# A mixture-of-experts block in macaron form on one core: mixers and routing issued by quads, and the router on raw rows

## The edit

- `x` is loaded by quads; the zero fill of the slots reads rows of 2048 bytes instead of 512, and the second group of `x` is loaded behind the first fill.
- The router transposes the raw rows (`xT`) with its weights centred once (`centre_router`), and `choose` multiplies the logits by `rstd`. Low halves are found after slots, quad by quad, and the scatter goes by quads.
- The last input channel of each projection carries the bias, so the evictions of `conv` and `v` are plain copies or SiLU on ScalarE; the bias of the output projection is added to the residual.
- The scan matrices `T`, `U`, `V` and `chunk_decay` are built by VectorE within run 0, not by ScalarE before it. The scale of the second weights is bounded by a sum of magnitudes on ScalarE, not by a maximum on VectorE.
- Mixers and routing are issued by quads on all engines, with work of the other group between. Two more PSUM banks serve the units.
- Statistics of the gathered rows of runs 0 and 2 are taken within the tiles of runs 1 and 3, and the end of run 3 is in four parts.

```diff
+        banks += [y[:, :] for y in y_ps]
...
             sp.wait_ge(zeros_ready, 1)
             zero_slots(0)
+            for k in range(QUADS):
+                load_x(1, k)
...
-                pool.wait_ge(halves_ready, r + 1)
                 pool.wait_ge(slots_ready, r + 1)
-                for k in picks:
-                    for j in range(STEPS):
-                        pool.indirect_dma_start(
...
+                for quad in range(QUADS):
+                    pool.wait_ge(halves_ready, QUADS * r + quad + 1)
+                    for k in range(2):
+                        for j in range(4 * quad, 4 * quad + 4):
+                            pool.indirect_dma_start(
...
@@ ScalarE @@
-            ssm_matrices()
             weights_hi()
...
-            chunk_decays()
...
+            for k in range(QUADS):
+                copy_turned("aT", 0, k)
+            silu_gates(0, 0)
+            silu_gates(0, 1)
+            silu_gates(0, 2)
+            copy_conv(0, 1)
+            silu_gates(0, 3)
...
+            wait_unit(act, ("o", 0, 3))
+            apply_norm(("a", 1), 1, 2)
+            copy_turned("aT", 1, 0)
+            copy_turned("aT", 1, 1)
+            apply_norm(("a", 1), 3)
...
+            apply_norm(("x", 2), 0)
+            split_high(2, 0)
+            copy_conv(1, 1)
+            silu_gates(1, 3)
...
@@ TensorE @@
+            def finish_mixer(g):
+
+                r = GROUPS + g
+                turn_gated(g, 0)
+                turn_gated(g, 1)
+                project(g, 0)
+                turn_gated(g, 2)
+                project(g, 1)
+                turn_gated(g, 3)
+                project(g, 2)
+                turn_resid(r, 0)
+                project(g, 3)
+                turn_resid(r, 1)
+                logits(r, 0)
...
@@ VectorE @@
+            def build_mats(i):
+
+                by_channel = lambda dst, c: dst[:, :, :].rearrange("p g (t c) -> p g t c", c=CPG)[:, :, :, c]
+                pairs = ((T, mT[:, :, :]), (U, mU[:, :, :]), (V, mV[:, :, 0:CHUNK]))
+                if i == 0:
+                    dve.wait_ge(ssm_back, 16 * 3 * CHUNK)
+                if i < 3 * CPG // 2:
+                    for n in (2 * i, 2 * i + 1):
+                        dst, src = pairs[n // CPG]
+                        c = n % CPG
+                        nc.vector.tensor_scalar(by_channel(dst, c), src, same_c[:, c:c + 1], None, ALU.mult)
...
+                    if r == 0 and i >= 1:
+                        build_mats(i - 1)
...
-            statistics(("c", 1, 0), LN_EPS_FFN)
-            scan_states(0)
-            gate_outputs(0)
-            combine(("c", 1, 0))
-            statistics(("a", 1), LN_EPS_BLOCK)
-            add_mixed(0)
-            statistics(("x", 2), LN_EPS_BLOCK)
-            take_conv(1)
-            split_rows(2)
...
+            add_mixed(0, 0)
+            measure(("x", 2), 0)
+            add_mixed(0, 1)
+            measure(("x", 2), 1)
+            apply_norm(("c", 1), 0)
+            scale_rows(("c", 1), 0, 1)
+            add_rows(1, 0, 1)
+            measure(("a", 1), 0, 1)
...
+            measure(("x", 2), 3)
+            find_norm(("x", 2), LN_EPS_BLOCK)
+            split_ones(2)
             choose(2)
+            split_low(2, 0, 1)
+            place_slots(2)
+            split_low(2, 2, 3)
+            place_owners(2)
+            add_out_bias(1)
+            for k in range(QUADS):
+                scan_states(1, k)
+            for k in range(QUADS):
+                gate_outputs(1, k)
+            for k in range(QUADS):
+                add_mixed(1, k)
+                measure(("x", 3), k)
...
+            for k in range(QUADS):
+                collect(3, [k])
+                measure(("c", 3), k)
+                find_norm(("c", 3, k), LN_EPS_FFN)
+                apply_norm(("c", 3, k), k)
+                scale_rows(("c", 3, k), k)
+                add_rows(1, k)
                 dve.sem_inc(x_final, 1)
```

More of the change, by code:

```diff
@@ L58 @@
 EXPONENT_BITS = 0x7F800000
+norms = [("x", 0), ("x", 1), ("c", 0), ("a", 0), ("c", 1), ("a", 1), ("x", 2), ("x", 3), ("c", 2)]
+norms += [("c", 3, k) for k in range(QUADS)]
+NORMS = len(norms)
 Tile = namedtuple("Tile", "n half half_laps slot slot_laps")
@@ L202, in build @@
         S1, INV1, S2, INV2, SH, INVH, INVY = (scales[:, k:k + 1] for k in range(7))
-        x_in = [sem(f"x_in{g}") for g in range(GROUPS)]
+        x_in = [[sem(f"x_in{g}_{k}") for k in range(QUADS)] for g in range(GROUPS)]
+        centred = sem("centred")
         small_in = sem("small_in")
@@ L319, in wait_normed @@
[L319 to L325, removed]
+        VECTOR_NORMED = [(("x", 0), 0), (("x", 0), 1)]
+        VECTOR_NORMED += [(("c", 0), 0), (("c", 0), 1), (("a", 0), 0), (("a", 0), 1), (("c", 1), 0), (("a", 1), 0)]
@@ L327, in wait_gathered, with norm_width, wait_normed @@
+        def norm_steps(key):
+            return slice(4 * key[2], 4 * key[2] + 4) if len(key) == 3 else slice(0, STEPS)
+        def norm_width(key):
+            return D - 1 if key[0] == "a" else D
+        def wait_normed(eng, key, quad):
+            for signal, order in ((normed_v, VECTOR_NORMED), (normed_s, SCALAR_NORMED)):
+                if (key, quad) in order:
+                    eng.wait_ge(signal, order.index((key, quad)) + 1)
         def wait_gathered(eng, g, times, quads=range(QUADS)):
@@ L443, in _ @@
                         store_tile(r, i - LAG)
-            stores = [(g, part) for g in range(GROUPS) for part in final_parts(GROUPS + g)]
+            stores = [(0, slice(0, STEPS))] + [(1, slice(4 * k, 4 * k + 4)) for k in range(QUADS)]
             for n, (g, at) in enumerate(stores):
@@ L565, in _, with copy_turned @@
             act.dma_start(w2_in, W2T_in).then_inc(ffn_in, 16)
-            def copy_turned(kind, g, k, last_reader):
-                if k == 0 and last_reader is not None:
-                    wait_unit(act, last_reader)
+            def copy_turned(kind, g, k):
                 key = (kind, g, k)
@@ L595, in apply_norm @@
                     for j in range(4 * quad, 4 * quad + 4):
[L596 to L606, removed]
+                        ins = nc.scalar.activation(xn[:, g, j, 0:width], src[:, g, j, 0:width], ACT.Identity,
+                                                   bias=shift[:, n, j:j + 1], scale=rstd[:, n, j:j + 1])
@@ new lines, in apply_norm, with split_high, turn_rows @@
+                    ins.then_inc(normed_s, 1)
+            def split_high(r, *quads):
+                g = r % GROUPS
+                for quad in quads:
+                    wait_normed(act, ("x", r), quad)
+                    at = slice(4 * quad, 4 * quad + 4)
+                    nc.scalar.activation(halves[:, g, at, 0:D - 1], xn[:, g, at, 0:D - 1], ACT.Copy)\
+                        .then_inc(highs_ready, 1)
+            def turn_rows(r, k):
+                key = ("xT", r, k)
+                wait_unit(act, key)
+                freed(nc.scalar.activation(routed[:, 4 * k:4 * k + 4, :], bank(key), ACT.Copy), key)
@@ L701, in _ @@
-            turn_rows(2)
-            silu_gates(1)
-            silu_conv(1)
+            for k in range(QUADS):
[5 more added lines that the diff above has]
+            silu_gates(0, 3)
+            copy_conv(0, 2)
+            copy_conv(0, 0)
+            copy_conv(0, 3)
+            for k in range(QUADS):
+                silu_conv(0, k)
+            for k in range(QUADS):
+                copy_turned("yT", 0, k)
@@ L704, in _ @@
+            copy_conv(1, 3)
+            for k in range(QUADS):
+                silu_conv(1, k)
+            for k in range(QUADS):
+                copy_turned("yT", 1, k)
+            wait_unit(act, ("logits", 2))
+            for k in range(QUADS):
+                turn_rows(3, k)
+            apply_norm(("x", 3), 0, 1, 2, 3)
+            split_high(3, 0, 1, 2, 3)
             exp_gap(2)
-            turn_gated(1)
-            apply_norm(("x", 3))
-            turn_rows(3)
             exp_gap(3)
@@ L761, in wait_all_emptied @@
             def wait_all_emptied(last):
-                for n in range(aux_index[last] + 1 - BANKS, aux_index[last] + 1):
+                for n in range(max(aux_index[last] + 1 - BANKS, 0), aux_index[last] + 1):
                     wait_emptied(pe, aux[n])
@@ L891, in _, with conv @@
-            pe.wait_ge(pool_const, 1)
+            def conv(g, k):
+                key = ("conv", g, k)
+                wait_bank(pe, key)
+                evicted(pe, "aT", g, sorted({(k - 1) % QUADS, k, (k + 1) % QUADS}))
+                for i in range(4):
+                    j = 4 * k + i
+                    for tap in range(3):
+                        ins = nc.tensor.matmul(bank(key)[:, i * D:(i + 1) * D], turned[:, j + tap, :], projT[:, tap, :],
+                                               start=(tap == 0), stop=(tap == 2))
+                ins.then_inc(aux_full, 1)
@@ new lines, in gate_product, with turn_conv @@
+            def gate_product(g, k):
```

(156 more changed lines are left out.)

658 lines of the change are left out of this document (309 added, 349 removed).

## What the kernel has to compute

```
x = x + 0.5 * ffn(layernorm(x))
x = x + mixer(layernorm(x))
x = x + 0.5 * ffn(layernorm(x))

def mixer(x):                      # along each sequence
    x1 = x @ w1_w.T + w1_b
    x_conv = silu(depthwise_conv3(x1, conv_w))
    h[t] = h[t-1] * sigmoid(A) + x_conv[t][..., None] * B_ssm      # 16 states a channel
    x_ssm[t] = einsum('bcs,cs->bc', h[t], C_ssm) + D_ssm * x_conv[t]
    v = silu(x @ v1_w.T + v1_b)
    return x_ssm * v @ w2_w.T + w2_b

def ffn(x):                        # 8 experts, 512 hidden, the best 2 of each token
    vals, idx = top_k(x @ Wr.T + br, 2);  w = softmax(vals)
    out = sum over e of (weight of e) * (gelu(x @ W1[e].T + b1[e]) @ W2[e].T + b2[e])
    return layernorm(out + x) * ln_w + ln_b
```

## The kernel as it stood

| what | value |
|---|---|
| three executions | median 772.5 us (771.74 to 776.76) |
| the profiled execution | 771.83 us, span 769.4 us |
| granted TensorE clock, mean | 0.734 of full speed |
| busy share of the span | PE 56%, DVE 54%, ACT 40%, POOL 35% |
| PE busy, 330 to 360, 400 to 440, 440 to 480, 480 to 500 us | 22.28, 27.67, 15.80, 11.17 us |
| DVE busy, the same stretches | 16.19, 23.34, 2.76, 13.35 us |
| longest waits of ACT, DVE on "remote" | 26.7, 25.8 us |
| chain that ended last | PE 44%, issue 24%, DVE 11%, POOL 7%, DMA 6%, another core or an unknown queue 5%, ACT 3% |

### Its profile

One profiled execution on the slowest core, in us unless ns is written; L12 is line 12 of the kernel. 1 busy time (PEld: TensorE's weight loads), 2 busy tenths in 40 slices (PEclk: granted clock), 3 DMA queues, 4 the chain that ended last, 5 costly groups with the idle time before them and its releaser, 6 DMA issues.

```text
span 769.4 us, 12934 instructions
## 1 busy us (share of the span) xinstructions
PE 429.9 (56%) x4155; PEld 368.3 (48%) x4155; DVE 418.3 (54%) x1047; ACT 307.2 (40%) x391; POOL 271.7 (35%) x300
## 2 busy tenths in 40 slices
PE   2250324998617980387998408546299851897000
PEld 1250203997406970276797305434199730797000
DVE  6798502865304879319888101664066530487665
ACT  3069313886315861305343001234088630585100
POOL 3178773001770007710002760037600177000771
PEclk9555655999757995588898755568599975799555
DMA  8857212344322431100000110014135441242221
GB/s 330 291 112 213 79 58 55 96 101 102 88 57 56 105 71 47 55 14 2 1 1 12 51 55 21 0 34 92 52 80 103 94 90 55 60 98 76 99 67 53
DMA packets 104399, 60.18 MB, mean 78 GB/s; under 512 B 63121, under 2 KB 98962, under 8 KB 103442
## 3 DMA queue, kind: packets, MB, share of 16 engines
q1 hardware_dynamic: 95570, 36.27, 19.5%
q0 software_dynamic: 8192, 16.79, 7.3%
q10 hardware_dynamic: 576, 6.29, 1.9%
HBM read 18.40 MB, written 28.87 MB: 61 GB/s over the span
## 4 chain that ended last, share of the span: by engine, by line
PE 44%; issue 24%; DVE 11%; POOL 7%; DMA 6%; another core or an unknown queue 5%; ACT 3%; SPq 0%; DVEq 0%; ACTq 0%
PE y_ps L796 6%; PE y_ps L798 5%; PE y_ps L800 5%; PE z_ps L779 5%; PE z_ps L781 5%; PE z_ps L780 5%; POOL slot_x L500 5%; DMA slot_x<-tile_y 4%; PE z_ps L828 2%; POOL stage L516 2%; PE z_ps L886 2%; PE z_ps L721 2%; DVE xn L1181 1%; PE z_ps L883 1%
## 5 line engine op out<-in xcount | busy, mean ns | idle before, releaser
L516 POOL DMA_INDIRECT stage<-slot_y,slots x128 | 129.2, 1009 | 276.1 <-issue 153.1
L500 POOL DMA_INDIRECT slot_x<-halves,slots x128 | 134.9, 1054 | 198.0 <-DVE slots L1063 141.2
L639 ACT ACTIVATE hid<-z_ps,scales 128x1024 f32<-128x1024 f32 x92 | 102.4, 1113 | 168.0 <-remote 132.7
L1139 DVE SCALAR_TENSOR_TENSOR turned<-hid,scales,turned 128x1024 f16<-128x1024 f32 x46 | 59.1, 1286 | 65.9 <-ACT turned L643 61.9
L1139 DVE SCALAR_TENSOR_TENSOR split_buf<-hid,scales,split_buf 128x1024 f16<-128x1024 f32 x46 | 59.1, 1286 | 65.6 <-ACT split_buf L643 58.7
L1148 DVE SCALAR_TENSOR_TENSOR tile_y<-y_ps,scales,vec 128x256 f32<-128x256 f32 x92 | 43.7, 478 | 82.8 <-remote 74.9
L796 PE MATMUL y_ps<-W2T,turned 128*128 x368 | 67.8, 225 | 16.3 <-issue 11.8
L800 PE MATMUL y_ps<-W2T,split_buf 128*128 x368 | 66.8, 223 | 14.1 <-issue 14.1
L796 PE MATMUL y_ps<-W2T,split_buf 128*128 x368 | 67.1, 223 | 12.5 <-issue 9.0
L798 PE MATMUL y_ps<-W2T,split_buf 128*128 x368 | 66.8, 223 | 12.1 <-issue 12.1
L798 PE MATMUL y_ps<-W2T,turned 128*128 x368 | 67.4, 224 | 10.3 <-issue 10.3
(11 more groups left out here) (216 smaller groups left out, 999.4 us busy)
## 6 DMA issues: line engine op xcount, KB each, us to landing
slot_y<-tile_y SPq DMA_DIRECT2D x92, 128.0 KB
slot_x<-tile_y SPq DMA_DIRECT2D x2, 2944.0 KB, 30.2
resid<-in_x SPq DMA_DIRECT2D x2, 1024.0 KB, 5.9
stage<-in_W1T ACTq DMA_DIRECT2D x1, 2048.0 KB, 10.1
stage<-in_W2T ACTq DMA_DIRECT2D x1, 2048.0 KB, 18.4
slot_x<-halves,slots POOLq DMA_INDIRECT x128
stage<-slot_y,slots POOLq DMA_INDIRECT x128
T<-in_W_last ACTq DMA_DIRECT2D x1, 1024.0 KB, 12.4
```

Source lines behind the costliest of these rows:

```text
L500: pool.indirect_dma_start(out=slot_x[g], in_=halves[:, g, j, :], in_offset=None, out_offset=bass.IndirectOffsetOnAxis(ap=slots[:, g, k, j: ...
L516: pool.indirect_dma_start(out=stage[:, g, k, j, :], out_offset=None, in_=slot_y[g], in_offset=bass.IndirectOffsetOnAxis(ap=slots[:, g, k, ...
L639: nc.scalar.activation(hid[:, half], z_ps[half][:, :, :], ACT.Gelu, scale=INV1).then_inc(gelu_done, 1)
L1139: nc.vector.scalar_tensor_tensor(hid_lo[tile.slot], hid[:, half], SH, hid_hi[tile.slot], ALU.mult, ALU.subtract).then_inc(h_ready, 1)
```

## Timing with the edit

Run time went down by 4.9%.

The changed kernel took 741.14 us (median of ten executions, 730.47 to 750.46); the kernel before took 775.71 us in as many (766.05 to 779.04). The ratio is 0.9505, 95% interval [0.9446, 0.9564]. The ratio leaves out executions marked as slow, so it is not the quotient of the two medians (0.955). The profiled execution took 742.11 us.

What follows compares the result with a forecast made beforehand. The prediction saw no engine full between run 1 and run 2, held by a serial order of mixers and routings and by standstills under gathers or scatters. Sum: 772 - 35 - 5 - 3 = 729 us, range 700 to 760.

Steps and rivals of the forecast that it cites:

- The middle: Between run 1 and run 2, 230 us with no tile computed: 35 us shorter.
- an earlier scatter of run 2: Between run 1 and run 2: the scatter begins 25 us earlier than 418.11 us.
- the tail behind it: From the end of the scatter of run 2 to the GELU table load at 512.73 us, about 50 us: loses 10 us.
- 23.00 us of TensorE from 286.55 us: Between run 1 and run 2: TensorE stands still, no operand missing, while GpSimd issues gathers or scatters; expected to stay.
- VectorE's wait of 25.29 us before 461.15: Between run 1 and run 2: VectorE stands still until the scatter begun at 418.11 us is through; expected to stay.
- The start: Zero fill of 30.22 us releases the first scatter; longer source rows and earlier slots start it about 5 us earlier.
- the tiles would follow the scatter: At the kernel's start: expert tiles begin earlier along with the first scatter, which starts about 5 us earlier.
- The end: Last collected rows, 754.81 to 765.05 us, plus final addition and store: statistics of four steps save about 3 us.
- The likeliest case of 729: Whole kernel: 729 us, with chance 0.88 for faster by over 1%.
- The way to 781 us: Whole kernel: more standstills and extra VectorE work eat the gains, about 781 us; slower by over 1% had chance 0.05.
- third wait like that of 25 us: In the slower case: another standstill of 25 us, like VectorE's under a scatter, falls on the chain.
- VectorE's extra work there, feared at 20 us: In the slower case: VectorE's extra work in run 0 costs 20 us more; otherwise scan matrices fit its gaps.

Runs made afterwards that it cites:

- run 0: Not a follow-up: expert tiles of group 0 in the first layer; runs 0 and 1 up to gather took 199.7 us before, 199.4 after.
- run 3: Not a follow-up: expert tiles of group 1 in the second layer; runs 2 and 3 up to gather took 198.1 us before, 195.9 after.
- run 2: Not a follow-up: expert tiles of group 0 in the second layer; the stretch before its first GELU took 223.9 us before, 188.3 after.
- run 1: Not a follow-up: expert tiles of group 1 in the first layer; its gather begins the stretch between the layers' expert runs.

## Review

### Why the time lay in the range and the parts of the gain did not

**The main cause.** The gain was made between the expert runs of the first and the second layer. That stretch became 35.6 us shorter (223.9 to 188.3 us), more than the whole span did (29.4 us), and the largest part that can be named is the router on raw rows. With statistics taken quad by quad, and transposes that need no normalised row, the choice of experts follows the last addition of a mixer after 9.2 and 4.8 us, before after 18.7 and 15.5: 20.2 us in two routings. With the routing of run 3 alone put back on normalised rows the way was 18.8 us, and the stretch between the runs 10.7 us longer (200.9 us against 190.2 in a kernel that has its end in two parts and is otherwise as changed). For the routing of run 2 the share is read from the trace, not tested. The convolutions and gates that ScalarE evicts come next: given back to VectorE they delayed the scatter of run 2 by 8 to 9 us and made the stretch 9.6 us longer (199.8 us). A third part is the bias of the output projection: its products took TensorE 13.7 us in the two mixers before. With them put back the ratio to the kernel before was 0.985, the nearest to 1 of the six kernels tried (0.982 with the evictions given back, with intervals that overlap); as its one trace is of its longest execution (782.59 us), no share of the 35.6 us is shown for the bias. The first scan of mixer 0 came 16.9 us earlier after the start of gather 1 (the gather of run 1) in the changed kernel's trace; of that no part is shown to belong to one edit, and kernels with the same code up to there differ by 6.6 us at this point.

**The middle, forecast 35 us, came out at 35.6.** That the sum fits is luck: both of its terms were off, and the errors cancelled. I gave 25 us to an earlier scatter of run 2 and 10 to the tail behind it. Counted from gather 1 the scatter came 15.6 us earlier (128.0 to 112.4), and from its start to the first GELU of run 2 the way fell by 20.0 (95.9 to 75.9). So the scatter's 25 us were 9 too many, and the tail of "about 50 us" that "loses 10" was 54.5 us from the scatter's end to the load of the GELU table and lost 21.4. From the scatter's start, 7.0 us were won up to mixer 1's last gate output, 4.8 to its last addition, where products of the bias had stood ahead of the projections with 2.07 us a quad, and 10.7 to the choice of experts; 2.6 were lost behind it.

**A standstill that was none.** The forecast took 23.00 us of TensorE from 286.55 us, which the chain of waits called "issue", for time with no operand missing. It was the opposite. In the trace of the kernel before, the timeline of VectorE and TensorE has:

```profile
308.31 2.17 DVE L987 TENSOR_SCALAR xn<-resid,rstd,shift 128x128 f32<-128x128 f32 x8
...
309.55 2.74 PE L721 MATMUL z_ps<-ident,xn 128*128 128x128 f32 x11 [23.00 <-issue]
```

VectorE worked without a pause from 287.03 us on statistics, normalisation and residual of group 0, and the first transposes began when it had normalised the first rows. "issue" says that the profile shows no releaser, not that there is none; here TensorE had no normalised row to transpose. The changed kernel has the same wait, 18.82 us.

**The real standstill.** That VectorE's wait of 25.29 us before 461.15 belonged to the scatter of run 2 was right, and so was that it would stay: 17.52 us after the change. With that scatter held back until mixer 1 was done it vanished. It is on the chain that ends last, as the forecast had it: in the changed kernel the chain holds 7.11 and 18.46 us of it, the scatter is through 34.3 us ahead of the first GELU of run 2, and that GELU follows the choice of experts of run 3's routing by 15 to 16.5 us, there and in five of the six kernels tried. Held back, the scatter took the standstill's place on the chain, and the stretch between the runs was 10.3 us longer. What the kernel would take with the scatter in its place and no standstill no run shows.

**The start, forecast 5 us shorter, was 3.0 longer.** The first scatter began 1.2 us earlier, not 5 (34.12 to 32.89 us): the zero fill was through at 30.4 us instead of 33.8, and then the scatter waited for the low halves of the rows from VectorE. The scales of the weights were ready at 51.3 us instead of 67.4. Then VectorE stood still under that scatter. The lines of the changed kernel's timeline of VectorE:

```profile
58.30 0.17 DVE L1084 TENSOR_TENSOR t<-rstd 128x16 f32<-128x16 f32 x1 [2.24 <-remote]
59.01 0.18 DVE L1085 TENSOR_TENSOR t<-t,var 128x16 f32<-128x16 f32 x1 [0.53 <-DVE t L1084]
60.41 0.18 DVE L1086 SCALAR_TENSOR_TENSOR rstd<-t,rstd 128x16 f32<-128x16 f32 x1 [1.22 <-issue]
61.11 0.18 DVE L1084 TENSOR_TENSOR t<-rstd 128x16 f32<-128x16 f32 x1 [0.53 <-DVE rstd L1086]
61.81 0.18 DVE L1085 TENSOR_TENSOR t<-t,var 128x16 f32<-128x16 f32 x1 [0.52 <-DVE t L1084]
63.20 0.17 DVE L1086 SCALAR_TENSOR_TENSOR rstd<-t,rstd 128x16 f32<-128x16 f32 x1 [1.22 <-issue]
```

The small instructions that find the norm of group 1 took from 51.36 to 66.87 us; before the change they took 3.7 us (39.10 to 42.79), though a scatter ran then too. The low weights, the slots of run 1 and the first GELU queued behind them. The failed step is that the tiles would follow the scatter: they also wait for VectorE. That the scatter causes these stops was not tested.

**The end, forecast 3 us shorter, was 5.6 longer.** The forecast had statistics of four steps instead of eight save about 3. They are not shorter by much, since each of their small instructions costs the same (0.16 to 0.19 us on four, eight and sixteen steps), and VectorE stops under the gather of run 3. With the end in two halves it stopped as well, and the end took 25.0 us from the start of the last gather, against 23.2 with four parts on the same chip. So the four parts do not explain the longer end; that the stops do is read from the traces, not tested.

**The range held.** 741.14 us lies within 700 to 760. The likeliest case of 729 was 12 us low, and the start and the end account for more than that: 8 us and 8.6 by the traces. The way to 781 us that the forecast named did not come: no third wait like that of 25 us joined the chain, and runs 0 and 1 took 199.4 us against 199.7, so VectorE's extra work there, feared at 20 us, cost nothing that shows. These two sizes do not add up to 781 us by themselves.

### What to carry to other kernels

Look for what a router, or any projection, can read before its input is normalised: a factor of the row can be multiplied into the few results, and a wait on the longest chain is gone. A wait named "issue" or "remote" is to be checked against the timeline of the engine that feeds it before it is called a standstill. And a standstill that a transfer causes is not removed for nothing by delaying the transfer: what comes next may wait for the transfer itself, and here it then started 10.3 us later.

### What the runs showed that was not expected

Under GpSimd's scatters and gathers VectorE stops, although the DMA engines are far from full. The two longest stops come back ahead of the third and fourth gate output of mixer 1 in the changed kernel and in four of the six kernels tried (6.1 to 7.9 and 17.5 to 21.8 us); the small ones fall at places that differ. ScalarE stops too: in the changed kernel it takes up mixer 1's transposes at 450.51, 5 us after the first were through (445.54). One row of the changed kernel's table of stretches (busy time of each engine, then the granted clock, the DMA share and GB/s):

```profile
405.00:480.00 75.00, 33.20 (x238) 30.71 (x236) 34.78 (x113) 17.74 (x38) 34.30 (x35) 0.68 0.13 40
```

In such stretches VectorE's small instructions often start 0.70 or 1.40 us apart (59.01, 60.41, 61.11, 61.81 us), where they otherwise follow each other in 0.2 us. Kernels with the same code up to there reached mixer 0's first scan 53.1 to 59.7 us after gather 1; the ten executions of the change spread over 20 us. What is being waited for no run shows. A candidate is code: the page lists two instruction queues with 39 and 22 packets of 0.64 and 0.18 MB.

```profile
q8 instruction: 39, 0.64, 0.3%
q14 instruction: 22, 0.18, 0.1%
```

The Trainium skill, page "Runtime: NRT & Kernel Launch", section "Instruction fetch mechanics", says that each engine's instructions are refilled by DMA in blocks of 16 KiB, and that crossing a block is "mostly hidden". The size agrees for one queue (0.64 MB over 39 packets is 16.4 KB a packet) and not for the other (8.2 KB). The trace also has the times of these packets. In the changed kernel one of the second queue starts at 417.75, just ahead of VectorE's two stops under the scatter of run 2, and takes 0.42 us; from 418.2 to 455.8 us none starts, and the stops end at 425.29 and 443.50. With the scatter held back one starts at 432.91, at the same place of the code, and no stop follows. So the packets' own time does not fill the stops; whether an engine waits for its code in another way was not tried.
